# Half a block of lead for the q, k, v products, w_up loaded early, one silu pass at the end, xn on ScalarE

## The chip, the cores and the metric

The kernel runs on the 8 cores of one Trainium2 chip. The batch of 16 sequences is split by sequence, two to a core, and the cores exchange nothing. The metric is the device time of the slowest core in microseconds. A core has five engines with queues of their own: TensorE (PE, with its weight loads PEld), VectorE (DVE), ScalarE (ACT), GpSimd (POOL) and SyncE (SP), which here issues the DMAs. They meet only at semaphores.

## The reference

For each sequence (1024 tokens, width 256) it computes a layer norm, latent attention with 16 heads and a rotation of half of q and k, and beside it a feed-forward path with ternary weights whose silu gates the attention's output:

```python
xn = _layernorm(x, axis=-1)
s = _L0_attn_ref(xn, ...)
g = _silu(_L0_ffn_ref(xn, w_up, w_down))
x = x + s * g
# attention, inside:
ct_q = x @ Wd_q_w + Wd_q_b
query = heads(ct_q @ Wu_q_w + Wu_q_b) + heads(_rope(ct_q @ Wq_r_w + Wq_r_b, cos, sin))
ct_kv = x @ Wd_kv_w + Wd_kv_b
key = heads(ct_kv @ Wu_k_w + Wu_k_b) + heads(_rope(x @ Wk_r_w + Wk_r_b, cos, sin))
value = heads(ct_kv @ Wu_v_w + Wu_v_b)
attn = softmax(einsum('bhqd,bhkd->bhqk', query, key) / scale)
out = einsum('bhqk,bhkd->bhqd', attn, value) @ Wo_w + Wo_b
# feed-forward, inside:
w_q = sign(w) * (abs(w) > 0.5 * mean(abs(w)))
linear(x, w) = einsum('bsd,fd->bsf', x / (rms(x) + EPS), w_q)
h = gelu(linear(x, w_up)); result = linear(h, w_down)
```

## The kernel before

**Two stages.** `project` makes q, k, v and the gate for all tokens of the core; `attend` then does scores, exponentials, products with the values, the output projection and the gating. The change is inside `project`, whose work is cut into N = 4 blocks of 512 tokens (two sequences of two blocks).

**A block in `project`.** `statistics`, `variances`, `roots` (a power on POOL) and `factors` make the layer norm's scales. `normalise` writes xn (f32), `scale_for_hidden` writes y, which is xn divided by its root mean square; `upper_part` (ACT) and `lower_part` (DVE) split y into two f16 parts. PE transposes xn (`transpose_xn`, read by `read_xT`) and both parts of y (`transpose_y`, read by `read_first_yT` on ACT and `read_second_yT` on DVE). From xT come the two compressed forms ct (`compress`) and k's rotated part (`k_angles`), from ct the rotated part of q (`q_angles`) and the unrotated parts (`q_rest`, `k_rest`) and `values`. DVE multiplies with the angles (`with_angles`), POOL combines (`rotate`), DVE adds the rest (`with_rest`) and takes the maximum (`largest`); ACT and POOL split q and k into f16 halves (`upper_heads`, `lower_heads`), and SP stores them to HBM for `attend` (`stores`).

**The hidden path.** It has KF = 8 slots of 128 hidden units. In slot f, PE runs `up(m, f)`, ACT runs `hidden` (gelu, square, cast to f16), DVE runs `lower_hidden` (the rest in f16), POOL adds the squares, and PE runs `down(m, f)` four slots later (LAG = 4), so that the last four products of block m stand in block m + 1. `sum_of_squares`, `mean_square`, `root_of_mean` and `gate_scale` make r, and `gates` (ACT) reads the products of w_down with silu and scale r. Gelu and silu need different tables on ACT, so each `gates` has a table load before and behind it (`want_table`).

**Weights.** w_up and w_down are rounded to three values on the chip: ACT sums their sizes (`sum_sizes`), PE totals them over the partitions (`total_sizes`), and DVE sets limits and writes the f16 tiles in two passes (`negative_weights`, `round_weights`).

**What sets the order.** Each engine's order is written out by hand. In block m, the projections of block m + 1 stand between the hidden slots of block m, two to a slot, so block 0's projections all come before the first `up`. PSUM has seven banks here: three for the hidden slots, two (DOWN) for w_down's products, and two (PAIR = 3, 4) that all other products use in turn, in the order of `pair_uses`. `claim` makes PE wait until the bank's last user has been read. In the last block the PAIR banks hold eight sampled products (`sampled`), whose maxima (`sampled_maxima`) give shifts for the first sequence's softmax; `set_all_negmax` ends them, and SP carries them out and back before attention starts.

## Time and profile before

| | us |
|---|---|
| median of 3 runs | 454.22 (454.0 to 455.21) |
| the profiled execution | 454.61 |
| its span, slowest core (3) | 452.8 |
| spans of the other cores | 447.9 to 452.2 |
| PE busy | 385.7 (85%) |
| ACT busy | 334.2 (74%) |
| DVE busy | 197.1 (44%) |
| POOL busy | 115.0 (25%) |

The profile is of the slowest core, and its times count from the first instruction. The busy shares are means over both stages: `project` ends at about 180 us, and the rest is attention. A busy PE is not a PE at its full rate: its granted clock is shown beside it, as a part of full speed.

### The profile page before, as it was taken

How to read it: one execution, taken by the hardware profiler on the slowest of the kernel's cores; microseconds unless marked ns; L12 is line 12 of the kernel's file. 1: busy time of each engine (PE TensorE's matmuls, PEld its weight loads, DVE VectorE, ACT ScalarE, POOL GpSimd, SP SyncE). 2: the span in 40 equal slices, each digit the busy share in tenths (PEclk: the TensorE clock that was granted, in tenths of full speed). 3: DMA queues.
4: the chain of work that ended last, by engine and by line, in shares of the span. 5: the costliest groups of instructions: out<-in, count | busy, mean ns of one | idle time of the engine just before them, and what ended most of it. 6: DMA issues, size and time to landing. Idle time of an engine off the chain costs nothing.

```text
span 452.8 us, 6332 instructions; the slowest of 8 cores (447.9 to 452.8 us)
## 1 busy us (share of the span) xinstructions
PE 385.7 (85%) x2366; PEld 139.2 (31%) x2366; DVE 197.1 (44%) x354; ACT 334.2 (74%) x416; POOL 115.0 (25%) x80
## 2 busy tenths in 40 slices
PE   7594969997998986999888888888899998888891
PEld 6252335554554654211111111111122221111250
DVE  4489998879565732122000005405511220066822
ACT  1404455467449686599999999999998889999700
POOL 4226475475366633000000000080000000005211
PEclk9978898999899989699999999999999999999997
DMA  7936104467203200100200502604300024023002
GB/s 196 223 111 186 47 0 156 116 134 176 75 1 99 87 6 2 46 1 0 49 1 6 113 1 37 164 11 102 87 2 23 25 61 79 1 50 97 17 25 75
DMA packets 24437, 30.50 MB, mean 67 GB/s; under 512 B 5104, under 2 KB 17200, under 8 KB 24400
## 3 DMA queue, kind: packets, MB, share of 16 engines
q1 hardware_dynamic: 24400, 30.04, 26.0%
q8 instruction: 20, 0.33, 0.3%
q14 instruction: 17, 0.14, 0.1%
HBM read 15.50 MB, written 10.55 MB: 58 GB/s over the span
## 4 chain that ended last, share of the span: by engine, by line
ACT 27%; PE 22%; issue 5%; DVE 5%; DVEq 0%
ACT probs L1564 27%; PE sums L1434 12%; PE scores L1468 4%; PE shared L1443 2%; DVE raw L1587 2%; DVE den_s L1609 2%; PE sums L1474 1%; PE shared L168 1%; PE scores L1505 1%; PE scores L1504 0%; PE scores L1537 0%; DVE o L1612 0%; PE sums L1443 0%; DVE den_max L1605 0%; PE scores L1522 0%
## 5 line engine op out<-in xcount | busy, mean ns | idle before, releaser
L1564 ACT ACTIVATE probs<-scores 128x1024 f32<-128x1024 f32 x256 | 236.7, 1156 | 13.0 <-PE scores L1468 12.8
L1434 PE MATMUL sums<-probs,v_ones 128*32 128x512 f32 x1024 | 136.4, 604 | 25.5 <-ACT probs L1564 19.4
L1468 PE MATMUL scores<-stack_q,stack_k 49*128 49x512 f16 x512 | 78.3, 384 | 3.5 <-PEq L229 3.5
L1740 POOL TENSOR_TENSOR gated_bias<-gate_s,bo_s 128x1024 f32<-128x1024 f32 x4 | 9.5, 2386 | 224.3 <-DMA x_r<-in_x 223.9
L1587 DVE COPY raw<-sums 128x512 f32<-128x512 f32 x16 | 11.1, 692 | 125.6 <-PE sums L1434 125.6
L1084 POOL TENSOR_TENSOR sq_sum<-sq_sum,sq 128x512 f32<-128x512 f32 x28 | 35.6, 1271 | 50.3 <-ACT sq L745 50.2
L1468 PEld LDWEIGHTS scores<-stack_q,stack_k 49*128 49x128 f16 x512 | 14.7, 94 | 106.9 <-ACT probs L1564 94.9
L1434 PEld LDWEIGHTS sums<-probs,v_ones 128*32 128x32 f32 x1024 | 20.6, 107 | 87.1 <-ACT probs L1564 81.8
L733 ACT ACTIVATE bank<-bank 128x512 f32<-128x512 f32 x32 | 18.7, 585 | 37.3 <-PE bank L499 37.3
L563 PE MATMUL bank<-wdn_t,h_parts 128*128 128x256 f16 x256 | 35.6, 287 | 4.8 <-ACT gate_s L727 4.1
L499 PE MATMUL bank<-xT,pack 128*128 128x512 f32 x64 | 34.7, 679 | 4.8 <-DVE xT L887 2.8
L499 PE MATMUL bank<-yT,wup_t 128*128 128x512 f16 x128 | 34.4, 393 | 0.0
L563 PEld LDWEIGHTS bank<-wdn_t,h_parts 128*128 128x128 f16 x256 | 25.9, 103 | 19.2 <-ACT gate_s L727 6.2
L898 DVE TENSOR_TENSOR h_parts<-bank,h_parts 128x512 f16<-128x512 f32 x32 | 21.9, 683 | 15.9 <-ACT h_parts L749 15.8
L1609 DVE RECIPROCAL den_s<-den_s 128x256 f32<-128x256 f32 (+1 forms) x16 | 28.0, 1752 | 0.6
L499 PE MATMUL bank<-ct,pack 128*128 128x512 f32 x48 | 24.7, 624 | 4.1 <-DVE rot_q L923 3.9
L499 PEld LDWEIGHTS bank<-xT,pack 128*128 128x128 f32 x64 | 13.0, 217 | 19.5 <-issue 13.2
L749 ACT CAST h_parts<-bank 128x512 f16<-128x512 f32 x32 | 18.6, 582 | 0.0
L499 PEld LDWEIGHTS bank<-yT,wup_t 128*128 128x128 f16 x128 | 12.9, 104 | 15.8 <-issue 7.3
L745 ACT ACTIVATE sq<-bank 128x512 f32<-128x512 f32 x28 | 16.8, 598 | 0.9
L175 DVE TENSOR_REDUCE maxima<-shared 128x16 f32<-128x512 f32 x8 | 5.5, 694 | 24.8 <-PE shared L168 24.8
L1657 DVE TENSOR_TENSOR gated<-shared,gate_s 128x256 f32<-128x256 f32 x10 | 4.2, 424 | 27.0 <-PE shared L1443 27.0
(128 smaller groups left out, 382.1 us busy)
## 6 DMA issues: line engine op xcount, KB each, us to landing
stack_q<-q_halves SPq DMA_DIRECT2D x48, 64.0 KB, 2.2
stack_k<-k_halves SPq DMA_DIRECT2D x48, 64.0 KB, 2.3
q_full<-rot_q SPq DMA_DIRECT2D x4, 512.0 KB, 4.3
k_full<-rot_k SPq DMA_DIRECT2D x4, 512.0 KB, 5.4
x_r<-in_x SPq DMA_DIRECT2D x4, 512.0 KB, 4.4
out<-x_r SPq DMA_DIRECT2D x8, 256.0 KB, 2.2
den_s<-raw SPq DMA_DIRECT2D x28, 64.0 KB, 2.3
o<-raw SPq DMA_DIRECT2D x28, 64.0 KB, 2.3
```

Source lines behind the costliest of these rows:

```text
L499: last = nc.tensor.matmul(out, w, m, start=(j == 0), stop=(j == len(pairs) - 1))
L563: last = nc.tensor.matmul(out, h_parts[:, i, f, t * P:(t + 1) * P], c["wdn"][:, f], start=(f == 0 and i == 0 and t % 2 == 0), stop=(f == K ...
L733: nc.scalar.activation(h, h, ACT.Gelu).then_inc(gelu_done, 1)
L745: nc.scalar.activation(sq[:, s % SQ_RING], h, ACT.Square).then_inc(sq_ready, 1)
L749: nc.scalar.copy(h_parts[:, 0, f], h).then_inc(hhi_ready, 1)
L898: nc.vector.tensor_tensor(h_parts[:, 1, f], region("up", m, f), h_parts[:, 0, f], ALU.subtract).then_inc(rd["up"], 1)
L1084: nc.gpsimd.tensor_tensor(total, total, sq[:, ((KF - 1) * m + f - 1) % SQ_RING], ALU.add).then_inc(sum_step, 1)
L1434: last = nc.tensor.matmul(sums[32 * j:32 * j + 32], v_ones[:, b, s % KT, g * GH + j], probs[:, s % 2, j], start=(s % KT == 0), stop=(s % K ...
L1468: mm = nc.tensor.matmul(scores[:, slot(G, s, i), r], sc.stack["k"][rows, g, col, s % KT * P:(s % KT + 1) * P], sc.stack["q"][rows, g, col, ...
L1564: nc.scalar.activation(probs[:, n % 2, 2 * i:2 * i + 2], scores[:, (2 * n + i) % RING], ACT.Exp, scale=SCORE_SCALE).then_inc(exp_done, 1)
L1587: nc.vector.tensor_copy(raw[:, G % 2, half * BT:(half + 1) * BT], sums[:]).then_inc(evacuated, 1)
L1609: nc.vector.reciprocal(den[rows, k, at], den[rows, k, at]).then_inc(rden_ready, 1)
```

## The change

Six things are done together.

1. The q, k, v work of a block is taken out of the block before it by halves: its `compress`, `q_angles`, `transpose_y` and `k_angles` stay there, in the last four slots (`second_slots`), and its `q_rest`, `k_rest` and `values` move into its own first four slots (`first_slots`), where the next block's xn is transposed too.
2. w_up is loaded ahead of pack2, the angles and the next x, and its sizes are summed as soon as it is there. The sizes' pass writes into the `below` space instead of `h_parts`.
3. `normalise` moves from DVE to ACT, as a product with rstd and a bias ln_shift = -mean x rstd, which is one more small DVE instruction per block; xT of block 0 is read by DVE instead of ACT. The loads of x wait for xn too.
4. `gates` of blocks 0 to 2 writes the scaled product without silu. Before the gates of block 3, the three are passed through silu in place. Six of the nine table loads go.
5. In the last block the eight sampled products move from the first four slots to slots 4 to 6, and DVE does `lower_hidden` ahead of the maxima.
6. DVE's and POOL's orders follow.

```diff
+    UNITS = {4: (0, 1, 2), 5: (3, 4, 5), 6: (6, 7), 7: ()}
...
-        if m == N - 1:
-            return [("max", 0, 2 * f + i) for i in range(2) if f < LAG] + [("ss", m - 1, 0)] * (f == 1)
+        if f < LAG:
+            return [[("qk", m, 4), ("qk", m, 5)],
+                    [("qk", m, 6)] + [("ss", m - 1, 0)] * (m > 0) + [("qk", m, 7)],
+                    [("xT", n, 0), ("xT", n, 1)] * (n < N),
+                    [("v", m, 0), ("v", m, 1)]][f]
+        if n == N:
+            return [("max", 0, u) for u in UNITS[f]]
...
         load("early_loaded")
+        sp.dma_start(raw["wup"], wup.rearrange("(k p) f -> p k f", p=P)).then_inc(weights_loaded["wup"], 16)
         load("pack_loaded")
         load("angles_loaded0")
-        sp.dma_start(raw["wup"], wup.rearrange("(k p) f -> p k f", p=P)).then_inc(weights_loaded["wup"], 16)
...
         sp.wait_ge(y_ready, 1)
+        sp.wait_ge(xn_ready, NT)
         load_x(2)
...
         def sampled(u):
-            sc.sampled_products(nc, pe, claim("max", 0, u), 0, u, 2)
+            sc.sampled_products(nc, pe, claim("max", 0, u), 0, u, len(PAIR))
...
+        def first_slots(m):
+            before = m - 1
+            up(m, 0)
+            q_rest(m, 0)
+            if m:
+                down(before, 4)
+            q_rest(m, 1)
+            up(m, 1)
+            k_rest(m, 0)
+            if m:
+                down(before, 5)
+                sum_of_squares(before)
+            k_rest(m, 1)
+            if m == 0:
+                total_sizes(1)
+            up(m, 2)
+            if m + 1 < N:
+                transpose_xn(m + 1)
+            if m:
+                down(before, 6)
+            up(m, 3)
+            values(m, 0)
+            if m:
+                down(before, 7)
+            values(m, 1)
...
+        def second_slots(m):
             n = m + 1
-            up(m, 0)
-            if m == 0:
-                transpose_xn(1)
+            up(m, 4)
             compress(n, 0)
-            if m:
-                down(m - 1, 4)
             compress(n, 1)
-            up(m, 1)
+            down(m, 0)
+            up(m, 5)
...
             for f in range(LAG, KF):
                 up(m, f)
-                for g in {4: (0, 1), 5: (2, 3), 6: (4,), 7: (5, 6)}[f]:
+                for u in UNITS[f]:
+                    sampled(u)
+                for g in {4: (0, 1), 5: (2, 3), 6: (4, 5), 7: (6,)}[f]:
...
         def sum_sizes(i, name):
             act.wait_ge(weights_loaded[name], 16)
-            nc.scalar.activation(h_parts[:, 1].rearrange("p k t -> p (k t)").bitcast(F32), raw[name], ACT.Abs,
-                                 accum_out=sums[:, i:i + 1]).then_inc(summed, 1)
+            if i:
+                act.wait_ge(ternary, 2)
+            nc.scalar.activation(below, raw[name], ACT.Abs, accum_out=sums[:, i:i + 1]).then_inc(summed, 1)
+        def normalise(n):
+            act.wait_ge(ln_step, LN_STEPS * n + LN_STEPS)
+            if n:
+                act.wait_ge(mm["xT"], 2 * n)
+            for t in range(NT):
+                nc.scalar.activation(xn[:, t], x_s[:, n % 2, t], ACT.Identity, scale=ln["rstd"][:, t:t + 1],
+                                     bias=ln["shift"][:, t:t + 1]).then_inc(xn_ready, 1)
...
-        def gates(m):
...
                 nc.scalar.activation(gate[:, m // HB, m % HB, t], bank[DOWN[t // 2]][:, t % 2 * D:(t % 2 + 1) * D],
-                                     ACT.Silu, scale=ms["r"][:, t:t + 1]).then_inc(rd["down"], 1)
+                                     function, scale=ms["r"][:, t:t + 1]).then_inc(rd["down"], 1)
+        def silu_of_gates(m):
+            act.wait_ge(rd["down"], NT * (m + 1))
+            g = gate[:, m // HB, m % HB].rearrange("p t d -> p (t d)")
+            nc.scalar.activation(g, g, ACT.Silu)
...
         def slots(m):
             n = m + 1
-            projecting = n < N
+            following = n < N
             hidden(m, 0)
-            if projecting:
+            if m == 0:
+                sum_sizes(1, "wdn")
+            if following:
+                normalise(n)
+            hidden(m, 1)
+            upper_heads(m, 0)
+            hidden(m, 2)
+            upper_heads(m, 1)
+            hidden(m, 3)
+            if following:
+                upper_part(n)
+            if m:
+                gates(m - 1, ACT.Identity)
+            hidden(m, 4)
+            if following:
                 read_ct(n, 0)
...
-            if m:
-                want_table(ACT.Silu, 2 * m)
-                gates(m - 1)
-                want_table(ACT.Gelu, 2 * m + 1)
...
         act.wait_ge(filled, 1)
         want_table(ACT.Gelu, 0)
-        for k in range(KD):
-            act.wait_ge(mm["xT"], k + 1)
-            nc.scalar.copy(xT[:, k], region("xT", 0, k)).then_inc(rd["xT"], 1)
+        normalise(0)
+        sum_sizes(0, "wup")
         upper_part(0)
         act.wait_ge(loaded["early_loaded"], 16)
         read_ct(0, 0)
         read_ct(0, 1)
-        sum_sizes(0, "wup")
         read_first_yT(0)
-        upper_heads(0, 0)
-        sum_sizes(1, "wdn")
-        upper_heads(0, 1)
-        act.wait_ge(ternary, 2)
         for m in range(N):
             slots(m)
         want_table(ACT.Silu, 1)
-        gates(N - 1)
-        want_table(ACT.Exp, 2 * N)
+        for m in range(N - 1):
+            silu_of_gates(m)
+        gates(N - 1, ACT.Silu)
+        want_table(ACT.Exp, 2)
...
+            nc.vector.scalar_tensor_tensor(ln["shift"][:], mv[:, :, 0], -1.0, ln["rstd"][:], ALU.mult, ALU.mult
+                                           ).then_inc(ln_step, 1)
...
-        def normalise(n):
+        def scale_for_hidden(n):
             dve.wait_ge(ln_step, LN_STEPS * n + LN_STEPS)
-            if n:
-                dve.wait_ge(mm["xT"], 2 * n)
-            for t in range(NT):
-                nc.vector.tensor_scalar(xn[:, t], x_s[:, n % 2, t], mv[:, t, 0:1], ln["rstd"][:, t:t + 1],
-                                        ALU.subtract, ALU.mult).then_inc(xn_ready, 1)
...
                 dve.wait_ge(stored["full"], 32 * n)
-                dve.wait_ge(low_ready, 2 * n)
-                dve.wait_ge(qk_max_ready, 2 * n)
+                dve.wait_ge(low_ready, 2 * n - 1 + i // 2)
+                dve.wait_ge(qk_max_ready, 2 * n - 1 + i // 2)
...
-        def slots_with_projections(m):
+        def first_slots(m):
             n = m + 1
-            normalising = n + 1 < N
-            if normalising:
+            if m == 0:
+                statistics(1)
+                variances(1)
+            with_rest(m, 4)
+            lower_hidden(m, 0)
+            with_rest(m, 5)
+            if m == 0:
+                factors(1)
+            with_rest(m, 6)
+            lower_hidden(m, 1)
+            with_rest(m, 7)
+            if n < N:
+                scale_for_hidden(n)
+            if m == 0:
+                limits_of(1)
+                negative_weights(1, "wdn")
+            largest(m, 0)
+            if m:
+                mean_square(m - 1)
+            if n < N:
+                read_xT(n, 0)
+            lower_hidden(m, 2)
+            if n < N:
+                read_xT(n, 1)
+            read_values(m, 0)
+            lower_hidden(m, 3)
+            if m:
+                gate_scale(m - 1)
+            read_values(m, 1)
+            if m == 0:
+                round_weights(1, "wdn")
```

PE, from the first transposes of xn to the first product with w_up (`yT,wup_t`). `pack,xn` are the transposes, `xT,pack` compress and k_angles, `ct,pack` q's and k's other products, `pack,ct` the values, `shared` the totals of the sizes. Before:

```order
L483 MATMUL bank<-pack,xn 128x128 x8
L499 MATMUL bank<-xT,pack 128x512 x4
L499 MATMUL bank<-ct,pack 128x512 x2
L537 MATMUL shared<-abs_sums,ones_s 128x1
L499 MATMUL bank<-xT,pack 128x512 x4
L493 MATMUL bank<-eye_s,y_parts 128x128 x16
L499 MATMUL bank<-ct,pack 128x512 x4
L499 MATMUL bank<-pack,ct 128x256 x4
L537 MATMUL shared<-abs_sums,ones_s 128x1
L499 MATMUL bank<-yT,wup_t 128x512 x4
```

and now:

```order
L487 MATMUL bank<-pack,xn 128x128 x8
L503 MATMUL bank<-xT,pack 128x512 x2
L541 MATMUL shared<-abs_sums,ones_s 128x1
L503 MATMUL bank<-xT,pack 128x512 x2
L503 MATMUL bank<-ct,pack 128x512 x2
L497 MATMUL bank<-eye_s,y_parts 128x128 x16
L503 MATMUL bank<-xT,pack 128x512 x4
L503 MATMUL bank<-yT,wup_t 128x512 x4
L503 MATMUL bank<-ct,pack 128x512 x2
```

The w_up product comes ahead of four products of q and k and of the values, and the total of w_up's sizes comes three products earlier.

DVE, where it reads the sums of squares (`ms_mean`) of the block before. Before, in block 1, between the angles (`rot_q`, `rot_k` from cos and sin) and the hidden parts (`h_parts`):

```order
L898 TENSOR_TENSOR h_parts<-bank,h_parts 128x512
L912 SCALAR_TENSOR_TENSOR rot_q<-bank,pack,sin_s 128x512
L914 SCALAR_TENSOR_TENSOR rot_q<-bank,pack,cos_s 128x512
L946 TENSOR_SCALAR ms_mean<-bank 128x4
L912 SCALAR_TENSOR_TENSOR rot_k<-bank,pack,cos_s 128x512
L914 SCALAR_TENSOR_TENSOR rot_k<-bank,pack,sin_s 128x512
L898 TENSOR_TENSOR h_parts<-bank,h_parts 128x512
L912 SCALAR_TENSOR_TENSOR rot_k<-bank,pack,sin_s 128x512
```

and now, in the same block, where `y` is the scaled input of the next block and `qk_max` the maximum of q:

```order
L921 SCALAR_TENSOR_TENSOR rot_k<-bank,pack,rot_k 128x512
L873 TENSOR_SCALAR y<-x_s,mean_var,ln_c 128x256 x4
L928 TENSOR_REDUCE qk_max<-rot_q 128x1
L944 TENSOR_SCALAR ms_mean<-bank 128x4
L885 COPY xT<-bank 128x512
L896 TENSOR_TENSOR h_parts<-bank,h_parts 128x512
L885 COPY xT<-bank 128x512
```

The read stood between products with the angles, and its bank's next user was a k_angles product; now it stands behind y and the maximum of q, right ahead of the reads of xT, and its bank's next user is the transpose of xn.

PE in the last block, at the sampled products (`k_diag,q_rows`, two matmuls each). Before, in its first four slots:

```order
L499 MATMUL bank<-yT,wup_t 128x512 x4
L168 MATMUL bank<-k_diag,q_rows 128x512 x2
L563 MATMUL bank<-wdn_t,h_parts 128x256 x8
L168 MATMUL bank<-k_diag,q_rows 128x512 x2
L499 MATMUL bank<-yT,wup_t 128x512 x4
L168 MATMUL bank<-k_diag,q_rows 128x512 x2
```

and now, in slots 4 to 6:

```order
L503 MATMUL bank<-yT,wup_t 128x512 x4
L168 MATMUL bank<-k_diag,q_rows 128x512 x6
L567 MATMUL bank<-wdn_t,h_parts 128x256 x16
L503 MATMUL bank<-yT,wup_t 128x512 x4
L168 MATMUL bank<-k_diag,q_rows 128x512 x6
L567 MATMUL bank<-wdn_t,h_parts 128x256 x16
```

One sampled product stood on each side of a product with w_down; now three stand in a row in front of two of those.

## Rows read from the trace of the kernel before

**Rows 1.** Stretches of 10 us: busy time by engine, granted clock, DMA share.

```profile
core 3: us, PE busy (x) PEld busy (x) DVE busy (x) ACT busy (x) POOL busy (x), PEclk, DMA share, GB/s
0.00:10.00 10.00, 7.24 (x37) 7.08 (x38) 4.15 (x20) 1.49 (x2) 5.47 (x7) 1.00 0.73 201
10.00:20.00 10.00, 6.61 (x20) 2.88 (x20) 5.98 (x12) 3.91 (x6) 0.14 (x1) 1.00 0.97 193
20.00:30.00 10.00, 8.46 (x28) 4.38 (x29) 5.72 (x7) 2.50 (x3) 2.35 (x2) 0.66 0.65 206
30.00:40.00 10.00, 6.76 (x22) 3.65 (x21) 9.79 (x27) 4.00 (x4) 6.39 (x5) 0.89 0.27 83
40.00:50.00 10.00, 7.24 (x19) 3.66 (x18) 9.96 (x17) 2.56 (x5) 4.26 (x2) 0.77 0.51 151
```

**Rows 2.** Timeline of the start: start us, us, engine, line, operation, idle before.

```profile
19.49 1.91 ACT L684 ACTIVATE h_parts<-h_parts 128x2048 f32<-128x2048 f32 x1 [2.71 <-DMA h_parts<-in_wup]
...
21.54 0.59 PE L537 MATMUL shared<-abs_sums,ones_s 128*128 128x1 f32 x2 [3.78 <-ACT h_parts L684]
...
27.12 2.34 DVE L856 SCALAR_TENSOR_TENSOR wup_t<-h_parts,limit,gate_s 128x2048 f16<-128x2048 f32 x1
```

**Rows 3.** Timeline, 30 to 62 us: the first w_up product.

```profile
38.24 1.87 PE L499 MATMUL bank<-yT,wup_t 128*128 128x512 f16 x4
```

**Rows 4.** Groups by line, 0 to 165 us: count, busy us, mean ns, idle before.

```profile
L898 DVE TENSOR_TENSOR h_parts<-bank,h_parts 128x512 f16<-128x512 f32 x28 | 19.1, 682 | 6.3 <-ACT h_parts L749 6.2
...
L923 DVE SCALAR_TENSOR_TENSOR rot_q<-bank,pack,rot_q 128x512 f32<-128x512 f32 x8 | 5.9, 742 | 0.5 <-PE bank L499 0.5
...
L930 DVE TENSOR_REDUCE qk_max<-rot_q 128x1 f32<-128x1024 f32 x4 | 4.8, 1210 | 0.0
...
L887 DVE COPY xT<-bank 128x512 f32<-128x512 f32 x6 | 4.0, 678 | 0.0
...
L912 DVE SCALAR_TENSOR_TENSOR rot_q<-bank,pack,cos_s 128x512 f32<-128x512 f32 x4 | 3.0, 750 | 7.2 <-PE bank L499 7.2
```

**Rows 5.** Timeline of PE, 96 to 118 us: the reads of xT.

```profile
107.11 1.06 PE L483 MATMUL bank<-pack,xn 128*128 128x128 f32 x8
108.02 1.04 PE L563 MATMUL bank<-wdn_t,h_parts 128*128 128x256 f16 x8
...
112.26 1.47 PE L499 MATMUL bank<-pack,ct 128*128 128x256 f32 x4 [2.34 <-DVE xT L887]
```

**Rows 6.** Timeline of PE, 132 to 150 us: products at full clock.

```profile
139.18 1.03 PE L499 MATMUL bank<-yT,wup_t 128*128 128x512 f16 x4
140.04 1.02 PE L499 MATMUL bank<-ct,pack 128*128 128x512 f32 x2
140.90 1.04 PE L563 MATMUL bank<-wdn_t,h_parts 128*128 128x256 f16 x8
...
147.27 1.04 PE L563 MATMUL bank<-wdn_t,h_parts 128*128 128x256 f16 x8
148.14 1.03 PE L499 MATMUL bank<-pack,ct 128*128 128x256 f32 x4
```

**Rows 7.** Waits, 0 to 165 us: total, times, longest us.

```profile
PE bank L563 <- ACT gate_s L727: 4.1, 3, 2.1
```

**Rows 8.** Timeline, end of the projection stage.

```profile
175.57 0.95 PE L573 MATMUL bank<-ones_s,sq_sum 128*128 128x1 f32 x8
...
176.38 1.89 PE L645 MATMUL shared<-wup_t 128*128 128x512 f16 x8
...
178.27 1.57 ACT L727 ACTIVATE gate_s<-bank,ms_r 128x256 f32<-128x256 f32 x4 [2.85 <-DVE ms_r L957]
```

**Rows 9.** One line's instructions, y: ns min, median, max; and block 1's in the timeline.

```profile
L875 DVE TENSOR_SCALAR y<-x_s,mean_var,ln_c x16: 400/406/1573, 10.6 to 110.1; 128x256 f32<-128x256 f32 x16
...
106.93 3.55 DVE L875 TENSOR_SCALAR y<-x_s,mean_var,ln_c 128x256 f32<-128x256 f32 x4
```

**Rows 10.** The page's DMA issues: KB each, median us to landing.

```profile
pack<-in_pack SPq DMA_DIRECT2D x1, 772.0 KB, 7.5
```

248 lines of the change are left out of this document (74 added, 174 removed).

## Prediction

> **What bounds the kernel now.** I read the page's busy shares first, then the table of 10 us stretches, then the timeline of the first stage. The program has two stages. From 182 us to the end it is attention, paced by ScalarE's exponentials; the change does not touch a line of it. Before that lies the projection stage, and there TensorE (PE) is the engine with the most to do: it ends its last product of that stage (the sums of squares of block 3) at 176.38 us, and the gates of block 3 and the table load behind it let attention start [rows 8]. So the question is when that last product ends.
>
> The stage splits at 38.24 us, where the first product with w_up starts [rows 3]. PE cannot start it sooner, because w_up is loaded behind 772 KB of other weights and the angles: its sizes are summed at 19.49, totalled at 21.54, and the rounding to three values starts only at 27.12 and takes 2.34 [rows 2]. Between 30 and 50 us VectorE (DVE) is busy 9.79 and 9.96 of every 10 us, and from 20 to 50 PE's granted clock is 0.66, 0.89 and 0.77 of full: a part of that time it stands at the lower of its two levels, 1.2 instead of 2.4 GHz [rows 1].
>
> After 38.24 I count PE's work from start-to-start times at full clock [rows 6]: a product with w_up (four matmuls of 512 columns, f16) 0.86, a product with w_down 0.87, a projection of one f32 matmul 0.86 (so 1.72 for the two-matmul ones, compress and k_angles), half a transpose of y 0.43 (its 8 x 128 columns are half of a w_up product's), a transpose of xn 0.91 [rows 5], a sum of squares 0.8 [rows 8], one sampled product 0.43 (half of a w_up product). A block needs 8 + 8 of the hidden products (13.8), its projections and transposes 15.5, its sum of squares 0.8. Before, work behind 38.24 is 108.4 us (four blocks of 13.8, three of 15.5, four sums, 3.4 of sampled products). It takes 176.4 - 38.2 = 138.1. So **29.7 us are lost** to waits and to the lower clock. Known pieces: 4.1 us of waits for the gates, three times [rows 7]; 2.34 us for xT in block 1, with the lower clock behind it (the same four records of the values' product take 1.47 there against 1.03 in block 2) [rows 5, 6].
>
> **The start.** w_up's load moves ahead of pack2. The core moves 201 and 193 GB/s in its first two stretches [rows 1]. x, the two eyes, pack1 and w_up are 1.89 MB, which with some 0.5 MB of later loads mixed in gives a landing near 12 us; pack2 (2.66 MB) then lands near 16.5 instead of about 10.7 (issued near 3.2, 7.5 us to land [rows 10]), the angles near 20. Bounds for w_up: 10 (nothing mixed in) and 14.5. ScalarE now makes xn (four 128x256 passes; nearest row the gates, four in 1.57 [rows 8]) and DVE reads xT, which puts the first compress about 0.6 later. Then: sizes of w_up 12.1 to 14.2 (1.91 [rows 2]), upper part of y to 15.3, lower part to 16.6, below-limit pass to 18.1, rounding to 20.4 (2.34 [rows 2]). On PE: compress 13.0 to 16.8, q_angles to 18.6, transposes of y to 19.5, k_angles to 22.9. **The first w_up product starts at 22.9 instead of 38.2.** In exchange q_rest, k_rest and values of block 0 (six products of 0.86, 5.1 us) now lie behind that point: the work behind it is 113.5.
>
> **Block 0.** PE is not the bound here. DVE runs from 20.4 with hardly a gap: it has the same work as before except xn, and q, k of block 0 plus w_down's rounding in one chain. By the means [rows 4] and in the new order: yT 0.7, angles 5.3, statistics 2.1 (28.5), rests and hidden 2.1, factors 2, rest 0.7 (33.3), a wait to 35.9 since ScalarE does hidden slot 1 only after xn of block 1, then 1.4, y 3.1, limits and below-pass 1.9, maximum 1.2, xT and hidden 2.1 (45.6), values and hidden 2.7, rounding 2.4, lower part 1.3, hidden and statistics 2.8 (54.8), angles and hidden 3.5, maximum, hidden, yT 2.6 (60.9). PE ends block 0 with down and k_angles at **63.8**. That is 40.9 us for 25.8 of work: 15.1 lost. With y clean (1.4) and factors clean (1.0) it is 39.4.
>
> **Blocks 1 and 2.** Work 30.1 each. The gates no longer load tables between hidden slots: gates come 1.6 us after r is ready, during values and compress, so the 4.1 us of waits [rows 7] go. What is late next is **xT**: the transpose of xn takes the bank that the sum of squares used, and DVE reads that bank (mean_square) only behind with_rest, y and the maximum of q. From the end of PE's k_rest (7.7 us into the block) that is 0.9 + 1.4 + 1.2 + 0.2, so 11.4, while PE is there at 8.6: a wait of 2.8. Two more of 0.2 to 0.3 in the angles: a clean block takes 33.2. The bound above: y runs beside GpSimd's low_q, and where that happened before its four passes took 3.55, against about 1.4 at the median of 406 ns a pass [rows 9]. I take 0.5 of it, and 1.5 for the lower clock, since a wait of 2.34 was followed by it [rows 5]: 35.2 each. So 63.8 + 70.4 = 134.2.
>
> **Block 3.** 27.5 of work (12 down products, 8 up, 8 sampled). First half 13, no wait. In the second half the sampled products stand in threes between up and down, on two banks, and DVE takes the hidden part before the first maximum: the third product waits for gates, gelu, square, cast, hidden and one maximum (0.9 + 1.9 + 0.7 + 0.7) less what PE has, 3.3; the sixth for 2.5; the last down product for 1.8 (before: the same kind, 0.7 to 1). That is 22.2 for the half; plus 2 for the clock: 37.2. The end: 134.2 + 37.2 = **171.4**, against 176.4: 5.0 earlier.
>
> **The tail.** Three silus over 1024 elements, about 1.0 each (half of a 1.91 pass [rows 2]), go between the Silu table and the last gates. ScalarE waits 2.85 there for DVE's r [rows 8], so 3.1 costs about 0.3 (zero if they take 0.95 each, 0.6 at 1.15). Attention is unchanged. Sum: 454.61 - 5.0 + 0.3 = 449.9 for the profiled execution; the median of the runs is 0.4 under it, so **449.5**.
>
> **The moves that cost nothing, with their cover:** the xn passes on ScalarE (1.6 a block) lie in its idle time, which is over half of the stretches shown [rows 1], except in block 0 where they are in the sum; the new wait of the x loads for xn is under the wait for y, with the statistics a half block later; the shift instruction is 0.2 a block. The stores of block 3 come half a block later in SP's queue, in front of the shifts for attention; the maxima end about 6 us before PE's last product, their path out and back takes as long as the start of attention allows, cover of about 2 us.
>
> **What the skill says on y.** In blocks 0 to 2 y's passes took from 400 up to 1573 ns, the longest beside a GpSimd subtraction [rows 9]. The Trainium skill (GPSIMD Engine Reference, Specifications) says that GpSimd shares its SBUF interfaces with VectorE, in contention with VectorE instructions in a two-port mode or with two SBUF inputs. By that every y that meets GpSimd work would be slow, which is rival 3; the trace agrees in block 1, not at the median.
>
> **Rivals.**
> (1) *Waits are short, the clock holds*: y meets no GpSimd work and no wait lowers the clock. 22.9 + 39.4 + 66.4 + 35.2 = 163.9, 12.5 earlier, less 0.3: 442.0. For it: block 1 before had one clock fall only. Against: the wait for xT is longer than the one that brought it. With parts of it 442 to 446.5.
> (2) *The early w_up is paid by pack2*: it is the row of loads that moves, not the bandwidth. If pack2 lands at 19.5, where w_up landed, q_angles start 2.7 later, and PE's clock falls in the gap (1.5): 453.7, no change.
> (3) *Slower*: one mechanism, mean_square's place behind y and the maximum. With y at 3.55 (another 1.6 per block over what I took) and the clock low for 4.4 us behind each wait (2.2 lost, 0.8 over what I took), each of the three blocks loses 2.4 more: 456.7. It decides from 1.6 us more in each block on, where all the gain is gone. For it: y's row of block 1. Against: it was so in one block of three before.
> (4) *The change does not do what it says*: block 0 stays bound by DVE, and w_up's early readiness buys nothing. That is half true in my sum already: 15 us earlier at the start, 10 given back.
>
> **Chances.** My forecast 0.48 (446.5 to 452.8), rival 1 0.24, rival 2 with its like 0.13, rival 3 0.15. A measurement of this kernel tells some 0.3% from no change (1.4 us). Faster 0.72, same 0.13, slower 0.15. The range 442.5 to 456.5 leaves out the ends of rivals 1 and 3.
>
> **What would show it.** First w_up product at 22 to 24 us; DVE without gaps from 20 to 60; block 0 of PE ending near 64; no PE wait on the gates; a wait of 3 to 4 us before the transposes of xn in blocks 1 and 2, released by the mean-square read, with a lower granted clock behind it; waits of 2 to 3 us among the sampled products; last sum of squares done at 171; attention of the same length. It is wrong if the first w_up product is behind 26, if xT waits for something else, or if attention starts later than 182.

## The result, and the profile after

The changed kernel takes 467.2 us at the median (464.4 to 487.5, 4 runs) beside 454.7 for the kernel before (454.0 to 466.0, 4 runs): a ratio of 1.0264, 95% interval 1.0228 to 1.0299. The longest run of each (487.5 and 466.0) was over 1.5% above its fastest, a slower state in which a die shows a lower granted clock, and the ratios leave such runs out. Timed again in a later session, the change gave 1.0263 (1.0239 to 1.0287). The prediction was 449.5 in a range of 442.5 to 456.5, a gain of 1%, and the change lost 2.6%. The profiled execution took 467.2, its slowest core spans 465.4.

The loss lies in the first stage, `project`. Here is the end of it, with the start of attention, from the timeline of the changed kernel; it answers to [rows 8].

```profile
188.03 0.95 PE L577 MATMUL bank<-ones_s,sq_sum 128*128 128x1 f32 x8
188.84 1.89 PE L645 MATMUL shared<-wup_t 128*128 128x512 f16 x8
...
190.73 1.57 ACT L733 ACTIVATE gate_s<-bank,ms_r 128x256 f32<-128x256 f32 x4
...
194.25 1.04 PE L1444 MATMUL scores<-stack_q,stack_k 49*128 49x512 f16 x4 [3.53 <-PEq L229]
```

Taking the start of the next product as its end, the last sum of squares ends at 188.84 where it ended at 176.38: 12.5 us later, which is the whole difference. From there to the first product of attention it is 5.4 us as before, and attention takes 271.2 us against 271.0.

The starts of the w_up products of the four blocks (first slot of each), from the timeline of PE, answer to [rows 3]:

```profile
26.59 1.03 PE L503 MATMUL bank<-yT,wup_t 128*128 128x512 f16 x4
...
72.36 1.03 PE L503 MATMUL bank<-yT,wup_t 128*128 128x512 f16 x4
...
110.03 1.03 PE L503 MATMUL bank<-yT,wup_t 128*128 128x512 f16 x4
...
147.65 1.03 PE L503 MATMUL bank<-yT,wup_t 128*128 128x512 f16 x4
```

So the sum can be laid beside the prediction's, term by term:

| stretch | predicted us | measured us | difference |
|---|---|---|---|
| to the first w_up product | 22.9 | 26.6 | +3.7 |
| block 0 | 40.9 | 45.8 | +4.9 |
| block 1 | 35.2 | 37.7 | +2.5 |
| block 2 | 35.2 | 37.6 | +2.4 |
| block 3, to the end of the last sum of squares | 37.2 | 41.2 | +4.0 |
| sum | 171.4 | 188.8 | +17.4 |

Nothing is off by much in one place; every stretch is off in the same direction. What PE waited for, in the waits of PE from 0 to 190 us (total, times, longest us):

```profile
PE bank L487 <- DVE ms_mean L944: 8.0, 2, 4.0
PE bank L503 <- DVE xT L885: 7.3, 2, 6.1
PE bank L168 <- DVE maxima L175: 5.7, 2, 3.4
PE bank L487 <- DVE rot_k L921: 5.7, 1, 5.7
PE bank L487 <- ACT xn L690: 3.5, 1, 3.5
PE bank L503 <- DVE rot_q L921: 2.0, 2, 1.9
PE bank L567 <- DVE h_parts L896: 1.6, 1, 1.6
```

The row of [rows 7], down products behind the gates with 4.1 us, is gone: this part of the change did what it says. But the seven rows shown stand for 33.8 us, and with two of about 1 us the list comes to 35.9; the same list of the kernel before, without the wait ahead of attention, comes to 27.1. And behind nearly every long wait the granted clock lies lower. The 10 us stretches (columns as in [rows 1]):

```profile
10.00:20.00 10.00, 7.64 (x17) 3.61 (x18) 5.71 (x13) 5.59 (x8) 0.00 (x0) 0.66 0.95 268
...
40.00:50.00 10.00, 3.65 (x12) 2.16 (x12) 9.96 (x10) 5.73 (x9) 7.25 (x5) 0.50 0.56 183
50.00:60.00 10.00, 9.21 (x21) 5.14 (x22) 8.67 (x15) 2.34 (x4) 2.28 (x1) 0.66 0.08 27
...
80.00:90.00 10.00, 6.01 (x25) 3.73 (x24) 6.65 (x10) 2.60 (x4) 6.20 (x4) 0.71 0.42 147
...
120.00:130.00 10.00, 7.14 (x32) 5.27 (x33) 5.34 (x9) 3.23 (x7) 4.82 (x4) 0.66 0.55 159
...
170.00:180.00 10.00, 7.67 (x32) 4.17 (x31) 3.70 (x5) 1.66 (x3) 1.27 (x1) 0.68 0.00 0
```

PEclk (third column from the end) reads 0.66, 0.50, 0.66, 0.71, 0.66 and 0.68; 0.50 over a whole stretch is the lower level, 1.2 GHz. The mean clock of the die fell from 0.962 to 0.937. One wait with what follows it, from the timeline of PE in block 1:

```profile
80.17 1.03 PE L503 MATMUL bank<-yT,wup_t 128*128 128x512 f16 x4
85.19 1.97 PE L487 MATMUL bank<-pack,xn 128*128 128x128 f32 x8 [3.99 <-DVE ms_mean L944]
86.95 1.92 PE L567 MATMUL bank<-wdn_t,h_parts 128*128 128x256 f16 x8
88.65 1.91 PE L503 MATMUL bank<-yT,wup_t 128*128 128x512 f16 x4
```

Compare the last three with the same records in [rows 5, 6]: they take 1.06, 1.04 and 1.03 there and nearly twice that here. From 91.5 on the products take 1.04 again. Why the wait is 3.99 is on VectorE, in its timeline of the same place:

```profile
81.04 2.90 DVE L873 TENSOR_SCALAR y<-x_s,mean_var,ln_c 128x256 f32<-128x256 f32 x4
83.86 1.21 DVE L928 TENSOR_REDUCE qk_max<-rot_q 128x1 f32<-128x1024 f32 x1
84.98 0.15 DVE L944 TENSOR_SCALAR ms_mean<-bank 128x4 f32<-128x4 f32 x1
```

ms_mean is a read of 0.15 us that frees the bank; y and a maximum stand ahead of it. In block 0 the same y is worse: its four passes take 6.68 us against 1.38 for the same four of block 0's own y, and GpSimd is at work through all of them. From the timelines of DVE and POOL, the answer to [rows 9]:

```profile
40.88 6.68 DVE L873 TENSOR_SCALAR y<-x_s,mean_var,ln_c 128x256 f32<-128x256 f32 x4
...
40.60 2.13 POOL L1092 TENSOR_TENSOR low_q<-rot_q,q_rows 128x1024 f16<-128x1024 f32 x1 [0.15 <-ACT q_rows L724]
42.70 1.31 POOL L1069 TENSOR_TENSOR sq_sum<-sq_sum,sq 128x512 f32<-128x512 f32 x1
43.97 2.17 POOL L1092 TENSOR_TENSOR low_k<-rot_k,high_k 128x1024 f16<-128x1024 f32 x1
46.10 1.31 POOL L1069 TENSOR_TENSOR sq_sum<-sq_sum,sq 128x512 f32<-128x512 f32 x1
```

The four passes of y, one by one, take 2.01, 1.35, 2.21 and 1.35 us. They end at 42.89, 44.16, 46.29 and 47.56, each about 0.15 us behind the end of one of the four GpSimd instructions (42.73, 44.01, 46.14 and 47.41): in this place each pass lasts as long as the GpSimd instruction beside it.

The start, answering to [rows 2]: ScalarE sums the sizes of w_up from 12.23, TensorE totals them at 17.82, and the rounding starts at 19.87 instead of 27.12. The load did what was asked.

```profile
10.99 2.03 PE L487 MATMUL bank<-pack,xn 128*128 128x128 f32 x8 [3.47 <-ACT xn L690]
...
14.28 3.75 PE L503 MATMUL bank<-xT,pack 128*128 128x512 f32 x4 [1.26 <-DVE xT L885]
```

Here PE stood still for 3.47 us, and the four matmuls of the first compress took 3.75, where in the kernel before eight took 3.67.

### The profile page after: what moved, and what is told of

It is laid out like the page before. It is cut to its first block, busy times and chain, and to the rows that moved or that the text cites. A ratio compares the mean times of both kernels' runs of the same rounds, so it can differ in the third digit from the quotient of the medians.

```text
span 465.4 us, 6332 instructions; the slowest of 8 cores (461.6 to 465.4 us)
## 1 busy us (share of the span) xinstructions
PE 389.1 (84%) x2366; PEld 142.6 (31%) x2366; DVE 196.2 (42%) x344; ACT 334.6 (72%) x421; POOL 114.1 (25%) x80
## 4 chain that ended last, share of the span: by engine, by line
ACT 26%; PE 21%; issue 5%; DVE 5%; DVEq 0%
ACT probs L1540 26%; PE sums L1410 11%; PE scores L1444 4%; PE shared L1419 2%; DVE raw L1563 2%; DVE den_s L1585 2%; PE sums L1450 1%; PE shared L168 1%; PE scores L1481 1%; PE scores L1480 0%; DVE o L1588 0%; PE scores L1513 0%; PE sums L1419 0%; DVE den_max L1581 0%; PE scores L1498 0%
## 5 line engine op out<-in xcount | busy, mean ns | idle before, releaser
L1069 POOL TENSOR_TENSOR sq_sum<-sq_sum,sq 128x512 f32<-128x512 f32 x28 | 36.7, 1310 | 57.0 <-ACT sq L756 57.0
L567 PE MATMUL bank<-wdn_t,h_parts 128*128 128x256 f16 x256 | 37.4, 298 | 1.6 <-DVE h_parts L896 1.6
L503 PE MATMUL bank<-yT,wup_t 128*128 128x512 f16 x128 | 37.2, 418 | 0.0
L503 PE MATMUL bank<-xT,pack 128*128 128x512 f32 x64 | 32.7, 647 | 1.4 <-DVE xT L885 1.3
L567 PEld LDWEIGHTS bank<-wdn_t,h_parts 128*128 128x128 f16 x256 | 27.2, 107 | 17.1 <-issue 9.7
L487 PE MATMUL bank<-pack,xn 128*128 128x128 f32 x32 | 7.8, 401 | 17.2 <-DVE ms_mean L944 8.0
L690 ACT ACTIVATE xn<-x_s,ln_shift,ln_rstd 128x256 f32<-128x256 f32 x16 | 8.3, 594 | 12.7 <-DVE ln_c L842 12.7
L503 PEld LDWEIGHTS bank<-xT,pack 128*128 128x128 f32 x64 | 12.6, 209 | 14.6 <-issue 12.5
```

What stands on the lines that cost most here:

```text
L503: last = nc.tensor.matmul(out, w, m, start=(j == 0), stop=(j == len(pairs) - 1))
L567: last = nc.tensor.matmul(out, h_parts[:, i, f, t * P:(t + 1) * P], c["wdn"][:, f], start=(f == 0 and i == 0 and t % 2 == 0), stop=(f == K ...
L1069: nc.gpsimd.tensor_tensor(total, total, sq[:, ((KF - 1) * m + f - 1) % SQ_RING], ALU.add).then_inc(sum_step, 1)
```

## The experiments

All times are medians of device time; the ratios are to the kernel before, run beside each, with a 95% interval. A difference of two ratios under some 0.004 says nothing.

**The order on VectorE (k1).**

```diff
+            if m:
+                mean_square(m - 1)
             with_rest(m, 7)
             if n < N:
                 scale_for_hidden(n)
...
             largest(m, 0)
-            if m:
-                mean_square(m - 1)
```

> The changed kernel with mean_square read before the last rest product instead of behind y and the maximum. Theory (the order on VectorE is the cause): the two waits of the xT transposes, 3.99 us each in blocks 1 and 2, fall to under 1, and the products behind them run at full clock; 8 to 12 us less than the changed kernel's 467.2, 455 to 459. Rival (VectorE is the bound, the wait only moves on to the reading of xT behind y): the values products wait instead, and 0 to 3 us are gained, 464 to 467.

Measured: 456.2 us, ratio 1.0004 (0.9973 to 1.0035), from 1.0264. The waits for ms_mean are gone, and the period of blocks 1 and 2 (from one sum of squares to the next) falls from 37.6 to 32.8. What the rival names is there too, but small: a wait of 1.69 for xT appears, since y still stands ahead of that read. The clock in 80 to 90 and 120 to 130 reads 1.00. So moving a read of 0.15 us ahead of y and a maximum is worth 4.8 us a block. The remaining wait of 1.69 has no lower clock behind it.

**Wait or clock? (k5).** The same two waits, one in block 1 and one in block 2, filled instead of removed.

```diff
+            if m and m + 1 < N:
+                for i in range(16):
+                    nc.tensor.matmul(shared[:], c["wup"][:, 0, 0:P], c["wup"][:, 1, 0:BT], start=True, stop=True)
             if m + 1 < N:
                 transpose_xn(m + 1)
```

> The changed kernel with 16 products into an unused bank (3.4 us at full clock) in the two waits of 3.99 us ahead of the xT transposes. Nothing that is waited for comes earlier. Theory (about half of what each wait costs is the half clock behind it): the wait is filled, the granted clock stays at 1.0 in 80 to 90 and 120 to 130, each block is 2 to 2.5 us shorter, 4 to 5 in all, time 462 to 463. Rival (the wait alone costs, the clock nothing): within 1 us of 467.2, or up to 1 us more.

Measured: 457.7 us, ratio 1.0064 (1.0039 to 1.0089). Nothing in blocks 1 and 2 is released earlier, and still they are shorter. From the timeline of PE, with its sums of squares at 77.99, 112.86 and 147.72, so periods of 34.9:

```profile
84.77 1.10 PE L487 MATMUL bank<-pack,xn 128*128 128x128 f32 x8 [0.55 <-DVE ms_mean L947]
```

The transposes take 1.10 instead of 1.97, and both stretches read a clock of 1.00. Of the 4.8 us that a wait cost, 2.8 are the clock (37.6 to 34.9) and 2.0 the wait itself (34.9 to 32.8 when it is removed). The total gained more than I expected, 9 instead of 4 to 5: block 3, which was not touched, also takes 32.0 instead of 34.3 between its sums, with the same waits in it. Counted from the sum of squares of block 2, the second of its waits for maxima, 2.33 us in both, stands at the same place within 1 us; in the 5 us behind 22 us from that sum the granted clock reads 1.00 (169.67 to 174.67) where it read 0.66 (175.65 to 180.65). Why the clock does not fall there in this run is open, so 2.3 of the 9 us are not the filled waits' own.

**The sampled products (k2).**

```diff
-                for u in UNITS[f]:
-                    sampled(u)
-                for g in {4: (0, 1), 5: (2, 3), 6: (4, 5), 7: (6,)}[f]:
-                    down(m, g)
+                for i in range(3):
+                    for u in UNITS[f][i:i + 1]:
+                        sampled(u)
+                    for g in downs[i:i + 1]:
+                        down(m, g)
...
-                lower_hidden(m, f)
                 for u in UNITS[f]:
                     sc.sampled_maxima(nc, dve, region("max", 0, u), 0, u)
+                lower_hidden(m, f)
```

> The changed kernel with the sampled products of the last half block set between the w_down products (product, down, product, down, product) and their maxima read ahead of lower_hidden. Theory (the waits in that half, 0.98 + 3.36 + 2.33 + 1.63 us, and the half clock behind them are made by the grouping of three products on two banks and by maxima behind lower_hidden): last sum of squares ends at 177 to 179 instead of 188.8, time 455 to 458. Rival (the ring of ScalarE and VectorE work, gates included, is what the half is paced by): 2 to 5 us gained, 462 to 465. Second rival: the shift rows' transfers, 8 us from negmax to loaded, hold the start of attention, so that the product ends earlier but the time falls by 6 at most.

Measured: 455.1 us, ratio 0.9994 (0.9963 to 1.0024). From the last sum of squares of block 2 to that of block 3 it is 24.8 us instead of 34.3. All the waits for maxima are gone, and no transfer of the shift rows holds attention: its first product is at 183.53, 6.2 behind the start of the last sum of squares, as in the changed kernel. From the timeline of PE, of the whole half:

```profile
162.89 1.05 PE L567 MATMUL bank<-wdn_t,h_parts 128*128 128x256 f16 x8 [1.94 <-ACT gate_s L735]
...
176.42 1.05 PE L567 MATMUL bank<-wdn_t,h_parts 128*128 128x256 f16 x8 [1.63 <-DVE h_parts L898]
177.30 0.95 PE L577 MATMUL bank<-ones_s,sq_sum 128*128 128x1 f32 x8
```

Two waits are left, for the gates and for the last hidden part. With half a block of lead the sampled products had to move into the last half block; that they cost 9.5 us was not the lead's doing but that of the grouping by three on two banks, with the maxima behind a hidden part that VectorE gets late from ScalarE (in the changed kernel after waits of 2.59 and 6.07 us). The edit changes both, and also moves the maximum of k (`largest(m, 1)`, 1.21 us, not shown above) behind the shifts; what each is worth alone was not tried.

**The place of y (k3).**

```diff
             with_rest(m, 7)
-            if n < N:
-                scale_for_hidden(n)
...
             read_values(m, 1)
             if m == 0:
                 round_weights(1, "wdn")
+            if n < N:
+                scale_for_hidden(n)
```

Its upper part also moves behind hidden slot 4 on ScalarE, and its lower part behind the statistics.

> The changed kernel with y (and its upper and lower parts) moved behind the reading of xT and of the values, where GpSimd is done with low_q and low_k. Theory (y beside GpSimd, 6.68 us in block 0 and 2.90 in block 1, stands ahead of what TensorE waits for): y takes 1.4 to 2 us, the waits of 6.08 in block 0 and 3.99 in blocks 1 and 2 shrink by 3 to 5 and by about 2.5 each, 8 to 14 us less with the clock, 453 to 459. Rival (whatever stands there meets GpSimd and takes as long): 0 to 3 us gained, 464 to 467.

Measured: 450.4 us, ratio 0.9863 (0.9793 to 0.9933), the largest gain of one edit. y takes 2.33 in block 0, 1.37 in block 1; the wait for xT in block 0 is 0.89 instead of 6.08, that for ms_mean 1.18 instead of 3.99, and the periods of blocks 1 and 2 are 32.0. It beats the kernel before by itself.

**Is it GpSimd that slows y? (u_nolow).** In block 0 the low parts of q and k are cut from 1024 to 4 elements a row.

```diff
-            nc.gpsimd.tensor_tensor(low[name][:], full[name], high(name, n // HB, tokens_of(n)), ALU.subtract
-                                    ).then_inc(low_ready, 1)
+            w = slice(0, 2 if n == 0 else BT)
+            nc.gpsimd.tensor_tensor(low[name][:, :, w], full[name][:, :, w],
+                                    high(name, n // HB, tokens_of(n))[:, :, w], ALU.subtract).then_inc(low_ready, 1)
```

> The changed kernel with GpSimd's low_q and low_k of block 0 cut from 1024 to 4 elements a row (the low parts of block 0 are left out, and so the attention's products of them are wrong in that place), which are 2.1 us each where y of block 1 is made. Theory (y in block 0 took 6.68 us because GpSimd works beside it): y takes under 4 us, the values' wait of 6.08 shrinks by as much, 3 to 5 us less than 467.2, 462 to 464. Rival (something else slows y, such as the stores and the load of x in 40 to 50 us): y at 6 us or more, 466 to 468.

The edit also has GpSimd set both low tiles to zero at the start of the kernel. Measured: 462.5 us, ratio 1.0168 (1.0143 to 1.0194). y in its old place:

```profile
39.95 2.33 DVE L873 TENSOR_SCALAR y<-x_s,mean_var,ln_c 128x256 f32<-128x256 f32 x4
```

One addition of GpSimd still lies beside it, and it takes 2.33 instead of 6.68; the wait for xT is 1.73 instead of 6.08. The DMA engines were as busy beside y as before (a share of 0.68 from 39.95 to 42.28, where it was 0.60 from 40.88 to 47.56), so the rival falls. The Trainium skill (GPSIMD Engine Reference, Specifications) says that GpSimd shares its SBUF interfaces with VectorE, in contention with VectorE instructions in a two-port mode or with two SBUF inputs. This run agrees that GpSimd's work holds VectorE up, with 4.35 us for one y; in which mode y ran, no row shows.

**xn back on VectorE (u_xn, then k9).** The third part of the change undone: VectorE makes xn behind the second rest product, ScalarE reads xT of block 0.

```diff
-            if following:
-                normalise(n)
             hidden(m, 1)
...
+            if n < N:
+                normalise(n)
             with_rest(m, 6)
```

> The changed kernel with xn made by VectorE again (xT of block 0 by ScalarE), in the first half block behind the second rest product. Theory (the move to ScalarE is nearly neutral: its 2.1 us lie in ScalarE's idle time after block 0, while VectorE would have 1.4 more ahead of the waits): blocks 1 and 2 up to 1.5 us longer each, the start and block 0 shorter by 1 to 3, 465 to 469. Rival (xn on ScalarE is what delays h_parts in block 0 and the start, and so a main part of the loss): 460 to 463.

Measured: 455.3 us, ratio 1.0002 (0.9980 to 1.0024). Both my theory and its rival were wrong: it gained some 12 us. y takes 1.37 in block 0 and 1.79 in block 1, though nothing was done to y. The timelines in block 0 say why:

```profile
32.15 1.05 ACT L724 CAST q_rows<-rot_q 128x1024 f16<-128x1024 f32 x1 [0.37 <-DVE rot_q L931]
...
35.59 2.11 POOL L1103 TENSOR_TENSOR low_q<-rot_q,q_rows 128x1024 f16<-128x1024 f32 x1
...
35.68 4.09 DVE L873 TENSOR_SCALAR xn<-x_s,mean_var,ln_rstd 128x256 f32<-128x256 f32 x4
```

In the changed kernel ScalarE made q_rows at 39.47, behind xn, which waited for the last of six small factors:

```profile
35.92 2.07 ACT L690 ACTIVATE xn<-x_s,ln_shift,ln_rstd 128x256 f32<-128x256 f32 x4 [4.68 <-DVE ln_c L842]
...
39.47 1.06 ACT L724 CAST q_rows<-rot_q 128x1024 f16<-128x1024 f32 x1
```

and GpSimd's low_q came at 40.60, on top of y. The meeting has not gone, it has moved: now xn stands beside low_q and takes 4.09 instead of 1.38, a loss of 2.7 us where y lost 5.3. Of the 9.6 us by which the last sum of squares starts earlier, 1.1 stand in the start, 3.2 in block 0, 0.9 and 2.2 in blocks 1 and 2, and 2.2 in block 3, where the waits are the same and only the clock differs, as in k5. So xn on ScalarE might cost only through y, or by itself. The kernel with all edits (below), in which y is out of the way, tells these apart when xn is given back there:

> The kernel with all four edits (y behind the values, out of the way of GpSimd) and xn made by VectorE again. In the changed kernel the same return gained 12 us, where 2 were expected at most. Theory (xn on ScalarE cost there only because it pushed GpSimd's low_q and low_k onto y): with y out of the way the return changes little, 436 to 440 against 438.2. Rival (xn on ScalarE holds back the hidden slots by itself): block 0's wait of 5.65 shrinks and the time falls to 434 or less. Second rival (VectorE is then the late one): 441 or more.

Measured: 437.8 us, ratio 0.9632 (0.9610 to 0.9654), beside 0.9636 with xn on ScalarE. With the four edits in place the move is neutral, as a sum: the first w_up product starts 2.8 us earlier (22.48 for 25.30), and in block 0 xn takes 4.20 beside GpSimd's low_q and the wait of 5.65 grows to 7.42. The kernel also lets xn wait for its two factors alone, which k6 does not. The changed kernel itself ran beside it:

> The changed kernel itself beside it, to have the 12 us that each single edit gained against times of the same chip and hour: 466 to 468 expected by its first runs (467.2), and a period of 37.6 us in blocks 1 and 2. Rival (its time varies by several us from chip to chip, as the block 3 clock does): 461 to 465.

Measured: 466.6, ratio 1.0263, waits and periods as in the first profile (3.99 twice, 37.6). So the gains of k1, k2, k3 and u_xn, 10 to 16 us against this median, are real and no difference of chips.

**The start (k4).** `WARM_START` 18 to 32.

> The changed kernel with 32 warming products at the start instead of 18, which end at about 10.5 us where 18 ended at 7.5. Theory (TensorE's idle 3.5 us ahead of the first transposes set the granted clock of 0.66 in 10 to 20 us): the clock there is 1.0, the first w_up product starts at 23 to 24 instead of 26.6, 2 to 3 us gained, 464 to 465. Rival (the start is set by ScalarE's xn and the landing of w_up): first w_up product within 1 us of 26.6, time within 1 us of 467.2.

Measured: 466.0 us, ratio 1.0228 (1.0168 to 1.0287), which the interval does not tell from the changed kernel. The trace shows an effect all the same: the stretch 10 to 20 reads 1.00 for 0.66, the first compress takes

```profile
13.89 1.96 PE L503 MATMUL bank<-xT,pack 128*128 128x512 f32 x4 [1.36 <-DVE xT L885]
```

instead of 3.75, and the first w_up product starts at 23.72 instead of 26.59. Its last sum of squares starts at 183.86 against 188.03, and the profiled execution spans 461.6 against 465.4, but that execution took 463.4, below the median of 466.0. The medians are 1.2 apart only; how much of the 2.9 us at the start lasts is not settled by this run. Nor do 32 products always hold the clock: in k6, below, the stretch 10 to 20 reads 0.83 with them and the first w_up product starts at 25.30.

**Parts of the change put into the kernel before (b1, b2, b3).** b1 loads w_up early; its sum of sizes, their total and its rounding move ahead too (not shown):

```diff
+        sp.dma_start(raw["wup"], wup.rearrange("(k p) f -> p k f", p=P)).then_inc(weights_loaded["wup"], 16)
         load("pack_loaded")
         load("angles_loaded0")
-        sp.dma_start(raw["wup"], wup.rearrange("(k p) f -> p k f", p=P)).then_inc(weights_loaded["wup"], 16)
```

> The kernel before with one part of the change: w_up loaded ahead of pack2, its size summed before y_parts, its rounding before q's angles. Theory (its wait of 3.78 us at the size and the half clock behind it are what a late w_up costs): first w_up product at 33 to 35 instead of 38.2, 3 to 5 us less than before, 450 to 452. Rival (the sums of w_dn, 3.24 us at 37.8, and VectorE's order hold the first w_up product anyway): 453 to 455.

Measured: 449.5 us, ratio 0.9887 (0.9861 to 0.9913); first w_up product at 33.36 instead of 38.24. b2 takes the gates as Identity and the silus at the end:

```diff
-                want_table(ACT.Silu, 2 * m)
-                gates(m - 1)
-                want_table(ACT.Gelu, 2 * m + 1)
+                gates(m - 1, ACT.Identity)
```

> The kernel before with one other part of the change: gates as Identity, silu of all blocks at the end in one table set. Theory (the waits of 0.96, 0.96 and 2.13 us for the gates and the half clock behind the last go, and the three silus at the end cost 0.3 to 3 since the first product of attention waits for the gates' banks): 2 to 5 us less than before, 450 to 453. Rival (VectorE's chain is late next, so that the waits pass to the down products' h_parts): 453.5 to 455.

Measured: 447.3 us, ratio 0.9837 (0.9815 to 0.9859). Three waits of 4.1 us in all were worth 7.4, more than either theory gave: one wait for the gates of 0.65 is left, and the tail cost nothing (attention starts 6.2 behind the start of the last sum of squares, as before). Both together, with 32 warming products:

> The kernel before with the two parts of the change that helped by themselves (w_up early, silu at the end) and 32 warming products, while q, k, v stay one block ahead. Theory (the parts add up: 0.989 and 0.984, and 1 to 2 us for the start): 440 to 443. The version with all four edits is at 438.2, so half a block of lead is worth 2 to 5 us once its waits are gone. Rival (the parts meet the same waits, VectorE being late in blocks 0 to 2): 444 to 447, and the shorter lead is worth more.

Measured: 442.6 us, ratio 0.9723 (0.9699 to 0.9746). The two parts alone multiply to 0.9726: they add up, and the 1 to 2 us forecast for the warming products do not show. Beside this the changed kernel's 467.2 means that its other parts, as they stood, cost some 25 us.

**All four edits to the changed kernel (k6), and two more (k7).**

> The changed kernel with all four edits: mean_square early, the sampled products set apart, y behind the values, 32 warming products. Theory (the four causes stand in different places and add up, but mean_square early and y late remove the same two waits): last sum of squares ends at 160 to 163 (171.6 with y late, less 9.5 for the samples, less 2 for the start), time 436 to 440. Rival (GpSimd, VectorE or the transfers of the shift rows become the bound once TensorE's waits go): 443 to 448.

Measured: 438.2 us, ratio 0.9636 (0.9611 to 0.9661). Together the edits gained 29.0 us where one by one they gained 41.1 (11.0, 12.1, 16.8 and 1.2), so they overlap. Blocks 1 and 2 have no wait of PE at all and a period of 30.86, and every stretch from 50 to 160 us reads a clock of 1.00. The longest wait that remains is in block 0:

```profile
39.77 1.94 PE L487 MATMUL bank<-pack,xn 128*128 128x128 f32 x8 [5.65 <-DVE rot_k L923]
```

k7 takes hidden slot 1 of block 0 ahead of xn on ScalarE, and lets xn wait for the factors that it reads:

```diff
-            act.wait_ge(ln_step, LN_STEPS * n + LN_STEPS)
+            act.wait_ge(ln_step, LN_STEPS * n + 2)
...
+            if m == 0:
+                hidden(m, 1)
             if following:
                 normalise(n)
-            hidden(m, 1)
+            if m:
+                hidden(m, 1)
```

> The kernel with all four edits and two more in ScalarE's order: in block 0 hidden(0, 1) ahead of the normalising of block 1, and the normalising waits for its two factors alone, not for the whole chain of six. Theory (in block 0 VectorE stands 3.04 us behind ScalarE's h_parts, which is behind xn, which is behind the last of the small factors, and that sets the wait of 5.65 ahead of the xT transposes): that wait falls to 1 to 2, 4 us and some clock gained, 432 to 435 against 438.2. Rival (xn itself is then the last to come): the wait stays above 4, 436 to 438.

Measured: **434.4 us, ratio 0.9545 (0.9523 to 0.9568)**, the fastest of all. The wait of 5.65 is now

```profile
37.06 1.36 PE L487 MATMUL bank<-pack,xn 128*128 128x128 f32 x8 [2.02 <-DVE rot_k L926]
```

Part of the 3.8 us stands in the start, where the first w_up product comes at 23.81 instead of 25.30. The two edits of the order were not tried apart.

So the half block of lead is no bad idea. From b3 (one block of lead, 442.6) to k6 (half a block, 438.2) about 4 us are gained. The two kernels differ in the lead and in the orders of the engines that came with it, so this is the worth of the whole, once its four places are mended; the lead alone was not measured.

## Why the prediction was wrong, step by step

The prediction named its own signs of being wrong, and two came true: the first w_up product stands behind 26 (26.59), and attention starts later than 182 (194.25).

**Right.** The prediction had the stage that decides, and attention untouched (271.2 against 271.0). It had w_up's landing (11.7 for about 12) and the sum of its sizes (12.2 for 12.1), and pack2 landed at 13.9, ahead of its 16.5, so rival 2 did not happen. The waits for the gates are gone, as it said. The three silus take 2.93 us in all and attention starts no later for them. The first half of block 3 takes 13.0. Block 0 is bound by VectorE (rival 4, which stood in the sum), and it ran on the forecast up to y, which starts 14.3 us behind the first w_up product for 14.4. The place of the xT wait and its releaser were right. In the second half of block 3 three waits were named in their order, with 3.3, 2.5 and 1.8 forecast and 3.36, 2.33 and 1.63 measured; a fourth, 0.98 behind the values' read of a bank, was not foreseen.

**The step that failed first: y beside GpSimd.** The prediction had the row that told it (y at 3.55 in block 1 of the kernel before, [rows 9]), put 3.1 us into block 0 and 0.5 more into the blocks 1 and 2, and let the median of 406 ns a pass outvote the row. It was 6.68 and 2.90: 3.6 more in block 0, which is most of the 4.9 missed there, and 1.0 more in blocks 1 and 2. The median spoke for no place with GpSimd in it. In the kernel before, GpSimd was idle all through the y of 46.48 and that of 73.03 (1.37 us each), so the trace agreed with the mechanism there too, where the prediction reads it as speaking against. An undisturbed median says nothing of a place where the disturber stands beside the work by construction: low_q and low_k follow ScalarE's q_rows and high_k, which follow the rests, and y was put right behind the rests. u_nolow, k3 and u_xn show it in three ways.

**The second: the clock behind a wait.** Taken at 1.5 us for a wait of 3.3, at 2 for the whole of block 3, and at nothing for the start. Measured: 2.8 behind each wait of 3.99 (k5), 2.9 in the start (k4), and a stretch at 0.50 and one at 0.66 in block 0. In block 3 three waits were forecast within 0.2 us, and yet the half took 28.2 instead of 22.2 and the 2 that I gave it for the clock; less the unforeseen wait of 0.98, some 3 us are left for it. This is the largest term: by these figures I estimate some 8.5 of the 17.4 us (2.9, 1.3 twice, 3). Apart from block 0 the long waits were near the forecast (3.99 for 3.3, and those of block 3), but in this kernel each wait above 2 us had the lower level behind it.

**The third: xn on ScalarE at almost no cost.** The sum had 0.6 us for it in the start and ScalarE's late hidden slot 1 in block 0, and nothing else. Its cover, ScalarE's idle time, was there. But the queue behind it was not followed to its end: hidden slot 1, q_rows, then GpSimd, then y on VectorE. u_xn gained some 12 us (2.2 of them in block 3, by the clock), and k9 shows the move neutral in total where y stands elsewhere, though by two differences that cancel. In the start the four passes took 2.08 for the 1.6 taken, and stood behind the whole chain of factors until 10.24. With the clock held, the first w_up product starts at 23.7 (k4); with xn on VectorE as well (k9) at 22.5, where the prediction had 22.9. So the clock (2.9) and xn's place (1.2) make up what was missed there.

**Rival 3** was the mechanism that happened: mean_square behind y and the maximum. Its price was 456.7, too low by 10. The 2.4 more that it gave a block is what blocks 1 and 2 show (2.5 and 2.4), though by another split, y's excess smaller and the clock's larger than it took. What it left out is the start (3.7), half of what block 0 missed (4.9, for 2.4) and block 3 (4.0). k1 alone gives back 4.8 us a block. The chance of 0.15 was low for a mechanism that the sum itself already contained in part.

## What to carry to other kernels

Where a change shortens a lead, go through each bank that is reused and ask what stands ahead of the read that frees it; a 0.15 us read behind 4 us of other work cost 4.8 us a block. Price a wait of TensorE with the clock behind it (3.99 us cost another 2.8, while one of 1.69 cost nothing more), and look for work, or idle products, to fill one that can't be removed. And follow a moved step through every queue it delays, to the last engine that shares something with another: here ScalarE's 2 us moved GpSimd's work onto VectorE's.

## What was not expected of the hardware

y of four 128x256 passes in f32 took 1.37 to 6.68 us with the same operands, by what GpSimd did at that time: in block 0 of the changed kernel each pass ended 0.15 us behind a GpSimd instruction. Two GpSimd subtractions less took 4.35 us from it, while GpSimd's own operations beside it hardly grew (2.13 and 2.17 for the subtractions, 1.31 for the additions, where 1.27 is usual). It can go the other way: an addition took 2.28 beside VectorE's subtraction for y's lower part, at 57.6 in the changed kernel.

Sixteen products in each of two blocks, whose result nobody reads, made the kernel 9 us faster (467.2 to 457.7); 5.5 of them stand in those blocks, where TensorE kept its upper level. In block 3 the same wait of 2.33 us had the granted clock at 0.66 behind it in some kernels (the changed one, k1, k3, k4) and at 1.00 in others (k5, u_xn), each read over the 5 us that begin 22 us behind the sum of squares of block 2; what decides between them was not tried.
